# A vision transformer's layer: the norms' standardising and the values' copy move from VectorE to ScalarE, a bias column to GpSimd, and the order of steps is a new one

### What is the reference?

```python
def tok(images):
    tokens = concat([class_token, patches @ W_map.T + b_map]) + positional
    x = (tokens - mean) / sqrt(var + 1e-5) * ln_w + ln_b     # over the whole image
    q, k, v = per_head(x, Wq, bq), per_head(x, Wk, bk), per_head(x, Wv, bv)
    return tokens + softmax(q @ k.T / 4) @ v
def attn(x):
    q, k, v = split(x @ w_qkv)
    return (gelu(q) @ gelu((k.T @ v) / 4)) @ w_proj + b_proj
def ffn(x):                      # 16 experts, 4 of them picked in 2 of 4 groups, and a shared one
    c = gates(route(sigmoid(x @ router_w.T + router_b)))
    h = silu(x @ gWg + gbg) * (x @ gWu + gbu)
    return sum_e(c * (h @ gWd + gbd)) + (silu(x @ sWg + sbg) * (x @ sWu + sbu)) @ sWd + sbd
h = tok(x)
h = h + attn(layernorm(h))       # "ln2": over the 192 channels of each token
h = h + ffn(layernorm(h))        # "ln3"
```

### What was edited?

The second step of both layer norms, (x - mean) * rstd, was one DVE instruction for each token tile; it becomes an ACT activation Identity with scale rstd and bias -mean * rstd. The bias column is made by GpSimd with two more small operations behind rstd. The copy of the values from PSUM goes from DVE to ACT. Two waits guard buffers that ACT now reads (h1 and h2). ORDER_OF_STEPS is replaced as a whole.

```diff
--- before.py
+++ after.py
@@ -62,7 +62,7 @@
 
 PE_STAGES = dict(EM=1, MEAN=1, VAR=1, XT=2, Q=3, K=3, V=1, S1=6, MT=1, S2=6, PV=3, OT=2,
                  XT2=1, KV=2, LQ=1, KVT=1, GW=1, Y=1, XT3=1)
-MADE = dict(variance=2, ln2_rstd=RSQRT_STEPS, ln3_rstd=RSQRT_STEPS, tokens=2, neg_mean=3, rstd=RSQRT_STEPS, normed=1, x_high=1,
+MADE = dict(variance=2, ln2_rstd=RSQRT_STEPS + 2, ln3_rstd=RSQRT_STEPS + 2, tokens=2, neg_mean=3, rstd=RSQRT_STEPS, normed=1, x_high=1,
             x_low=1, x_turned=2, q_high=3, q_made=3, k_high=3, k_made=3,
             v_made=1, row_max=6, max_turned=1, probs=6, heads_out=3, recip=2,
             heads=2, h1=2, h1_biased=1, ln2=6, ln2_high=1, ln2_low=2, x2_turned=1, kv=2,
@@ -96,17 +96,17 @@
 
 
 ORDER_OF_STEPS = """
-    b.S2/2 b.S2/3 U/0 DN/12 b.S2/4 b.S2/5 G/1 SPLIT/0 a.XT2 ROUTE/2 b.PV/0 b.PV/2 a.N1 b.PV/1 ROUTE/3
-    U/1 a.KV/0 CT b.OT/0 CB/0 CB/1 CB/2 b.OT/1 a.XT G/2 DN/13 a.XT/1 a.KV/1 b.LN2S a.Q/0 a.Q/1 a.Q/2 U/2
-    b.EM a.K/0 SPLIT/1 a.XS b.LN2A b.EM_END G/3 DN/0 a.K/1 a.K/2 a.LQ CB/3 SPLIT/2 U/3 a.V a.KVT b.MEAN
-    G/4 a.S1/0 a.S1/1 DN/1 b.XT2 b.VAR SPLIT/3 U/4 b.KV/0 CB/4 b.KV/1 b.N1 G/5 CB/5 a.S1/2 a.S1/3 DN/2
-    CB/6 U/5 a.S1/4 SPLIT/4 b.XT G/6 b.XT/1 a.S1/5 b.Q/0 U/6 DN/3 a.KVM CB/7 SPLIT/5 a.MT b.Q/1 b.Q/2
-    b.LQ G/7 a.GW b.K/0 DN/4 U/7 SPLIT/6 b.K/1 b.K/2 b.KVT G/8 a.S2/0 SPLIT/7 CB/8 b.V U/8 a.Y a.S2/1
-    b.KVM G/9 a.LN3S CB/9 U/9 a.S2/2 SPLIT/8 b.S1/0 DN/5 a.S2/3 G/10 a.S2/4 a.S2/5 SPLIT/9 CB/10 U/10
-    G/11 b.S1/1 U/11 SPLIT/10 b.S1/2 a.PV/0 a.PV/1 G/12 b.S1/3 b.GW b.XS SPLIT/11 DN/6 a.LN3A U/12
-    b.S1/4 b.Y a.PV/2 b.S1/5 DN/7 b.LN3S G/13 a.OT/0 a.OT/1 b.LN3A CB/11 a.EM a.XT3 a.LN2S a.EM_END U/13
-    SPLIT/12 DN/8 b.XT3 b.MT a.MEAN DN/9 HL a.LN2A RT a.VAR SPLIT/13 ROUTE/0 DN/10 b.S2/0 b.S2/1 ROUTE/1
-    G/0 DN/11
+    a.MT SPLIT/5 G/7 b.Q/1 DN/3 b.Q/2 b.K/0 U/7 SPLIT/6 a.Y b.K/1 b.K/2 b.V G/8 b.KVT a.S2/0 SPLIT/7
+    CB/9 DN/4 U/8 G/9 a.S2/1 b.S1/0 SPLIT/8 b.KVM DN/5 CB/10 U/9 a.S2/2 b.S1/1 G/10 a.S2/3 a.PV/0 a.LN3S
+    U/10 SPLIT/9 b.S1/2 a.S2/4 DN/6 a.XS G/11 CB/11 b.S1/3 b.GW a.PV/1 U/11 b.S1/4 SPLIT/10 a.S2/5 DN/7
+    a.LN3A G/12 b.Y SPLIT/11 b.LN3S a.PV/2 U/12 b.S1/5 a.OT/0 a.OT/1 G/13 a.EM b.LN3A a.LN2S b.MT b.XS
+    SPLIT/12 a.XT3 a.EM_END U/13 b.XT3 HL DN/8 a.MEAN RT ROUTE/0 G/0 b.S2/0 DN/9 a.VAR b.S2/1 SPLIT/13
+    U/0 b.S2/2 b.S2/3 DN/10 a.N1 DN/11 b.S2/4 b.S2/5 ROUTE/1 DN/12 G/1 a.LN2A ROUTE/2 a.XT ROUTE/3
+    b.PV/0 b.PV/1 b.PV/2 SPLIT/0 U/1 CT DN/13 a.XT2 CB/0 a.XT/1 b.OT/0 b.OT/1 G/2 CB/1 CB/2 a.KV/0 a.Q/0
+    CB/3 a.Q/1 DN/0 b.LN2S a.KV/1 U/2 a.Q/2 SPLIT/1 a.K/0 a.K/1 b.EM CB/4 a.K/2 CB/5 G/3 b.LN2A a.V
+    b.EM_END SPLIT/2 a.LQ U/3 a.S1/0 DN/1 b.MEAN G/4 a.S1/1 U/4 b.XT2 b.VAR a.KVT SPLIT/3 G/5 CB/6
+    a.S1/2 a.KVM b.KV/0 CB/7 SPLIT/4 b.KV/1 U/5 b.N1 a.S1/3 b.LQ G/6 a.S1/4 b.XT b.XT/1 U/6 CB/8 a.S1/5
+    a.GW b.Q/0 DN/2
 """
 
 
@@ -250,6 +250,7 @@
 
         xs = norms(shared, "xs", [TR, 2, 6 * 64], F16)
         xt2 = shared("xt2", [128, 3, TC], F16)
+        shift = norms(two, "shift", [TR, 2])
         eps, exponent = sb("eps", [TR, 2]), sb("exponent", [TR, 2])
         work, work1 = norms(two, "work", [TR, 2]), two("work1", [TR, 1])
         kv, gkv, gw = two("kv", [TR, 4 * C + 64]), two("gkv", [128, C]), two("gw", [128, 2, 2, C], F16)
@@ -554,6 +555,8 @@
                 pool.drain()
 
                 pool.wait_ge(sem["heads"][a], nth("heads", i, t))
+                if later(i):
+                    pool.wait_ge(sem["ln2"][a], nth("ln2", i - 1, 5))
                 pool.wait_ge(sem["tokens"][a], nth("tokens", i))
                 nc.gpsimd.tensor_tensor(h1[a][:, t, :], tok[a][:, t, :], ms[a][:, t, :], ALU.add
                                         ).then_inc(sem["h1"][a], 1)
@@ -562,6 +565,12 @@
                 pool.drain()
                 pool.wait_ge(sem[name][a], nth(name, i, 3))
                 rsqrt(i, a, rs2[name][a], bna[name][a][:, :, 1], work[name][a], name + "_rstd")
+                pool.wait_ge(sem[name + "_rstd"][a], nth(name + "_rstd", i, 1))
+                nc.gpsimd.tensor_tensor(work[name][a][:, :], bna[name][a][:, :, 0], rs2[name][a][:, :], ALU.mult
+                                        ).then_inc(sem[name + "_rstd"][a], 1)
+                pool.wait_ge(sem[name + "_rstd"][a], nth(name + "_rstd", i, 2))
+                nc.gpsimd.tensor_scalar(shift[name][a][:, :], work[name][a][:, :], -1.0, None, ALU.mult
+                                        ).then_inc(sem[name + "_rstd"][a], 1)
 
             def lows_of_norm(i, a, name):
                 pool.drain()
@@ -681,6 +690,13 @@
                 nc.scalar.activation(ks[a][:, 2 * k:2 * k + 2, :], two_tiles(("K", a, k)), ACT.Copy
                                      ).then_inc(sem["k_high"][a], 1)
 
+            def values(i, a, k):
+                act.wait_ge(sem["V"][a], nth("V", i))
+                if later(i):
+                    act.wait_ge(sem["PV"][a], nth("PV", i - 1, 2))
+                nc.scalar.activation(vp[a][:, :, :, 0:16], ring_bank(("V", a, 0))[0:TR, 0:2 * C].rearrange(
+                    "p (t h d) -> p t h d", t=2, d=DH), ACT.Copy).then_inc(sem["v_made"][a], 1)
+
             def exponents(i, a, j):
                 act.wait_ge(sem["S2"][a], nth("S2", i, j))
 
@@ -702,6 +718,17 @@
 
             def highs_of_norm(i, a, name):
                 stage = {"ln2": "XT2", "ln3": "XT3"}[name]
+                src = h1[a] if name == "ln2" else h2[i % 2][a]
+                if name == "ln2":
+                    act.wait_ge(sem["h1"][a], nth("h1", i, 1))
+                else:
+                    act.wait_ge(sem["h2"][a], nth("h2", i))
+                act.wait_ge(sem[name + "_rstd"][a], nth(name + "_rstd", i, RSQRT_STEPS + 1))
+                if used(i, a):
+                    act.wait_ge(sem[name + "_low"][1 - a], nth(name + "_low", i - 1 + a, 1))
+                for t in range(2):
+                    nc.scalar.activation(xn[name][a][:, t, :], src[:, t, :], ACT.Identity, scale=rs2[name][a][:, t:t + 1],
+                                         bias=shift[name][a][:, t:t + 1]).then_inc(sem[name][a], 1)
                 act.wait_ge(sem[name][a], nth(name, i, 5))
                 if used(i, a):
                     act.wait_ge(sem[stage][1 - a], nth(stage, i - 1 + a))
@@ -804,7 +831,7 @@
                 nc.scalar.activation(hid[0:n, u % HID_SLOTS, 0, 0:FT], ub[u % 2][0:n, 0:FT], ACT.Copy
                                      ).then_inc(pair_sem["hidden_high"], 1)
 
-            walk(dict(MEAN=moments, N1=high_of_x, XT=x_out, Q=high_of_q, K=high_of_k, S2=exponents,
+            walk(dict(MEAN=moments, N1=high_of_x, XT=x_out, Q=high_of_q, K=high_of_k, V=values, S2=exponents,
                           PV=heads_out, LN2A=lambda i, a, k: highs_of_norm(i, a, "ln2"), XT2=x2_out,
                           KV=kv_out, LQ=gelu_q, KVT=gelu_kv, KVM=high_of_kv, GW=proj_high, XS=high_of_patches, LN3A=lambda i, a, k: highs_of_norm(i, a, "ln3"),
                           XT3=x3_out, ROUTE=router_exp, CT=gate_rows, G=gate, SPLIT=high_of_hidden))
@@ -911,11 +938,6 @@
                 nc.vector.scalar_tensor_tensor(out=tiles, in0=tiles, scalar=low_rows[:, 1:2], in1=two_tiles(("K", a, k)),
                                                op0=ALU.mult, op1=ALU.add).then_inc(sem["k_made"][a], 1)
 
-            def values(i, a, k):
-                dve.wait_ge(sem["V"][a], nth("V", i))
-                nc.vector.tensor_copy(vp[a][:, :, :, 0:16], ring_bank(("V", a, 0))[0:TR, 0:2 * C].rearrange(
-                    "p (t h d) -> p t h d", t=2, d=DH)).then_inc(sem["v_made"][a], 1)
-
             def row_max(i, a, j):
                 dve.wait_ge(sem["S1"][a], nth("S1", i, j))
                 nc.vector.tensor_reduce(mx[a][:, :, 2 * j:2 * j + 2].rearrange("p t y -> p y t"),
@@ -945,21 +967,9 @@
                 for t in range(2):
                     nc.vector.bn_aggr(bna[name][a][:, t, :], bns[name][a][:, t, :]).then_inc(sem[name][a], 1)
 
-            def standardise(i, a, src, name):
-
-                dve.wait_ge(sem[name + "_rstd"][a], nth(name + "_rstd", i, RSQRT_STEPS - 1))
-                if used(i, a):
-                    dve.wait_ge(sem[name + "_low"][1 - a], nth(name + "_low", i - 1 + a, 1))
-                for t in range(2):
-                    nc.vector.tensor_scalar(xn[name][a][:, t, :], src[a][:, t, :], bna[name][a][:, t, 0:1], rs2[name][a][:, t:t + 1],
-                                            ALU.subtract, ALU.mult).then_inc(sem[name][a], 1)
-
             def statistics2(i, a, k):
                 dve.wait_ge(sem["h1"][a], nth("h1", i, 1))
                 statistics(i, a, h1, "ln2")
-
-            def standardise2(i, a, k):
-                standardise(i, a, h1, "ln2")
 
             def proj_out(i, a, k):
                 dve.wait_ge(sem["proj_high"][a], nth("proj_high", i))
@@ -969,15 +979,14 @@
             def y_out(i, a, k):
                 dve.wait_ge(sem["Y"][a], nth("Y", i))
```

(11 more changed lines are left out.)

### What does the profiler show before the change?

How to read it: one execution, slowest core, us unless ns; L and a number is a source line. 1 busy time by engine, 2 the same in 40 slices (tenths; PEclk the granted TensorE clock), 3 DMA queues, 4 the chain that set the end, 5 groups by cost and what they waited for, 6 DMA issues and landing times.

```text
span 5011.1 us, 143158 instructions
## 1 busy us (share of the span) xinstructions
PE 4858.5 (97%) x51968; PEld 3727.1 (74%) x51968; DVE 4372.4 (87%) x9843; ACT 3327.4 (66%) x6657; POOL 2713.0 (54%) x3556
## 2 busy tenths in 40 slices
PE   2899999999999999999999999999999999999998
PEld 1677777777777777777777777777777777777776
DVE  5688888888888888888888889888889888888886
ACT  1666766667667667667667667667667667666664
POOL 1455555555555555555555555555555555555553
PEclk8899999999999999999999999999999999999999
DMA  2112211212212212212112112121122121122111
GB/s 89 38 50 58 56 48 55 61 46 59 61 45 59 59 47 59 59 47 59 58 48 59 54 52 59 49 57 58 50 58 58 49 58 56 46 58 59 46 45 48
DMA packets 240444, 272.72 MB, mean 54 GB/s; under 512 B 33153, under 2 KB 232584, under 8 KB 239496
## 3 DMA queue, kind: packets, MB, share of 16 engines
q1 hardware_dynamic: 239752, 263.57, 18.2%
HBM read 241.56 MB, written 21.27 MB: 52 GB/s over the span
## 4 chain that ended last, share of the span: by engine, by line
PE 90%; issue 3%; DVE 2%; ACT 2%; DMA 1%; POOLq 1%; SPq 0%; POOL 0%; ACTq 0%; DVEq 0%
PE bank_g L1142 16%; PE bank_u L1142 14%; PE ring L1142 7%; PE bank_d L1418 6%; PE ring L1268 6%; PE bank_d L1419 6%; PE bank_d L1420 6%; PE ring L1226 4%; PE ring L1252 4%; PE ring L1177 3%; PE ring L1198 3%; PE ring L1155 2%; PE ring L1156 2%; PE ring L1157 2%; PE ring L1324 2%
## 5 line engine op out<-in xcount | busy, mean ns | idle before, releaser
L619 POOL TENSOR_TENSOR hid<-ga,hid 128x394 f16<-128x394 f32 (+1 forms) x896 | 871.9, 973 | 902.7 <-ACT hid L804 801.9
L1418 PE MATMUL bank_d<-wd_high,hid 128*100 128x192 f16 (+1 forms) x3584 | 894.0, 249 | 0.0
L1419 PE MATMUL bank_d<-wd_low,hid 128*100 128x192 f16 (+1 forms) x3584 | 882.1, 246 | 0.0
L1420 PE MATMUL bank_d<-wd_high,hid 128*100 128x192 f16 (+1 forms) x3584 | 882.0, 246 | 0.0
L921 DVE TENSOR_REDUCE mx<-ring 100x4 f16<-100x788 f32 x768 | 740.1, 979 | 83.5 <-PE ring L1226 80.3
L1142 PE MATMUL bank_g<-xp,w_high 128*128 128x394 f16 x2688 | 746.4, 332 | 8.5 <-DVE ga L1088 7.7
L1142 PE MATMUL bank_u<-xp,w_high 128*128 128x394 f16 x2688 | 743.1, 331 | 0.5 <-DVE ga L1107 0.4
L692 ACT ACTIVATE probs<-ring 100x800 f32<-100x800 f32 x768 | 613.9, 835 | 193.4 <-PE ring L1252 184.0
L792 ACT ACTIVATE th<-bank_g,half_gbias 128x394 f32<-128x394 f32 (+1 forms) x896 | 523.3, 584 | 241.2 <-PE bank_g L1142 232.3
L1111 DVE SCALAR_TENSOR_TENSOR ga<-th,ga 128x394 f32<-128x394 f32 (+1 forms) x896 | 598.2, 668 | 30.8
L1142 PE MATMUL bank_g<-xp,w_low 128*128 128x394 f16 x1792 | 591.9, 330 | 0.0
(11 more groups left out here) (208 smaller groups left out, 12120.4 us busy)
## 6 DMA issues: line engine op xcount, KB each, us to landing
xin<-in_x SPq DMA_DIRECT2D x128, 600.0 KB, 4.7
cs<-gates_turned SPq DMA_DIRECT2D x512, 147.8 KB, 2.9
cs<-gates_turned SPq DMA_DIRECT2D x512, 98.5 KB, 2.8
cs<-gates_turned SPq DMA_DIRECT2D x512, 49.2 KB, 2.7
out<-res SPq DMA_DIRECT2D x64, 300.0 KB
qs<-mxt SPq DMA_DIRECT2D x256, 2.3 KB
probs<-in_w_split SPq DMA_DIRECT2D x1, 1728.0 KB, 7.4
gates_turned<-ct SPq DMA_DIRECT2D x64, 24.6 KB, 1.5
```

The lines of the kernel that those rows point to most:

```text
L619: nc.gpsimd.tensor_tensor(hid[0:n, u % HID_SLOTS, 1, 0:FT], ub[u % 2][0:n, 0:FT], hid[0:n, u % HID_SLOTS, 0, 0:FT], ALU.subtract).then_inc ...
L1418: mm(dst, high, wd_high[0:n, m, :], start=u == 0 and t == 0, stop=False)
L1419: mm(dst, high, wd_low[0:n, m, :], start=False, stop=False)
L1420: last = mm(dst, low, wd_high[0:n, m, :], start=False, stop=u == UNITS - 1 and t == 1)
```

### What were the times without the change?

| what | before |
|---|---|
| time, median of 3 runs | 5015.52 us (5015.01 to 5017.88) |
| the profiled execution's own time | 5012.88 us |
| its span | 5011.1 us |
| PE busy | 4858.5 us (97%) |
| PE weight loads busy | 3727.1 us (74%) |
| DVE busy | 4372.4 us (87%) |
| ACT busy | 3327.4 us (66%) |
| POOL busy | 2713.0 us (54%) |
| mean granted TensorE clock | 0.992 |
| PE's one wait at the start, for the first patches' low part | 79.4 us |

### Faster or slower?

The kernel now needs 1.1% more time.

The changed kernel takes 5067.9 us (median of 4 runs, 5066.29 to 5073.2) against 5015.67 us before (4 runs, 5015.01 to 5017.88): a ratio of 1.0107, 95% interval 1.0091 to 1.0123. It is 52 us slower; the forecast was 9 us faster.

What follows compares the result with a forecast made beforehand. The prediction took TensorE to bound the kernel: matmuls unchanged, perhaps 5 to 8 us net from stalls and 2 or 3 us from fewer turns, together some 9 us, so 5015.5 - 9 = 5006 us, range 4982 to 5032 us.

Steps and rivals of the forecast that it cites:

- TensorE bounds the kernel, and little can be won: Steady part, 2000 to 3000 us: PE busy 995.79 us, DVE 891.97; an order without stalls would win 4.2 us per 1000.
- the 20 us taken as the ceiling: Roughly 4700 us between start and end: an order without a single stall wins about 20 us, at 4.2 us per 1000.
- The sizes of the moved work: Normalisations and values' copy: DVE loses 302 us, ACT gets 241 us (171 and about 70), GpSimd 130 us.
- All three stay clearly below PE, and none of this work is PE's: DVE, ACT and GpSimd after the move: all less busy than PE, so matmuls unchanged; perhaps 5 to 8 us net won.
- VectorE's stalls, 8 us, mostly gone: PE's waits for DVE's gate products, 7.7 us in all: mostly gone once DVE is freed.
- The forecast's way to a slower end: ACT's in-order queue: serving norms delays second scores' exponentials, 0.2 us for each of 128 images (26 us), without gains 5041 us.
- Fewer turns between first and last step help by 2 or 3 us: Filling and draining: patches to last down projection span about 3.3 turns in place of 3.7, helping by 2 or 3 us.

### Why was the prediction wrong?

**The main cause.** The new order puts GpSimd's longest operation, the 2.46 us float16 remainder of a patch matrix, at the moment when VectorE multiplies the last unit's two gate factors. VectorE's product takes 2.55 us there in place of 0.57, in 61 of the 64 turns, once in each turn of the steady part. Behind it in VectorE's queue are the router's logits, behind these in ScalarE's queue the exponentials of the second scores, and TensorE finds the PSUM banks still unread: it stands idle 12.9 us of every 1000, where it was 4.2. With the two GpSimd jobs there exchanged, and all the moved work and the rest of the new order kept, the kernel took 5004.08 us in place of 5067.9, and the product 0.83 us; compared matmul by matmul, all but 0.02 us of the 1.04 us a turn between the two kernels is TensorE's one wait at these scores. With GpSimd's operation cut to 200 of 1200 columns for one image it took 5005.34 us. The same cut in the kernel before, for both images, gave 10 us only.

**TensorE bounds the kernel, and little can be won.** This held. TensorE's matmuls are unchanged, and with the meeting undone it was busy 999.52 us of 1000, so the 4.2 us per 1000 were nearly all won there. The same kernel was 9 us faster than the one before (5004.08 against 5013.09 beside it), which is less than the 20 us taken as the ceiling: in the profiled executions TensorE's idle time fell by 19.7 us, but its busy time, whose ends are modelled, grew by 8.7 us, and the sum had no term for that.

**The sizes of the moved work.** ScalarE's normalisations took 249 us, not the 171 estimated from a copy of 200 columns with constant scale and bias (334 ns); with scale and bias from a column for each partition, 192 columns take 535 ns. The copy took 62 us (forecast 70), GpSimd's two operations 108 us (forecast 130). None of these misses decided anything: ScalarE had these 311 us of new work in the two runs near 5005 us as well. The Trainium skill (ScalarE: Activation LUTs, What ACT_TABLE_LOAD costs) has 186 ns plus 0.833 ns a column, and about 93 ns for each such column operand; an estimate from it is 532 ns for this instruction, and the trace agrees with 535.

**"All three stay clearly below PE, and none of this work is PE's": VectorE, ScalarE and GpSimd keep free time, so the matmuls' time is unchanged and the stalls give 5 to 8 us net.** This is the step that failed. It took free time on each engine, summed over the span, as proof that the work would fit, and priced each instruction at its mean from the trace of before. But the duration of a VectorE instruction depends on what GpSimd does at that moment: with both changes VectorE's gate products took 127 us more in all, with no change to them, and the one that held up other queues 2.55 us. Nothing stood in the sum for such a meeting, although the trace before held a product of 1.13 us beside the same GpSimd operation. And VectorE, 84% busy, was late just where two other queues waited for it in turn: TensorE's wait for the exponentials grew by 40.7 us. The place decides, not the sum: with the moved work in the old order the products took 726.1 us, as long as in the changed kernel (725.1), one of them 1.78 us a turn, and TensorE lost nothing there: VectorE came to it sooner and was through no later than before.

**VectorE's stalls, 8 us, mostly gone.** They stayed (7.7 us before, 8.9 after). All 7 of these waits of TensorE for gate products lie in the last 100 us before and the last 102 us after, where the pipeline empties, so freeing VectorE in the steady part could not shorten them.

**The forecast's way to a slower end.** It named the wait that grew, TensorE's for the exponentials (from 20.9 to 61.6 us), and 5041 us for it, from a stall of 0.2 us for each image. The reason that it gave, that ScalarE would delay them by serving the norms in the same queue, was not the one. ScalarE was not full but waiting: it stood idle 1.61 us ahead of the router's exponential in the turn shown, 102 us in all, and 4.1 us in all once the two GpSimd jobs were exchanged.

**Fewer turns between first and last step help by 2 or 3 us.** Not borne out. Filling and draining together gained nothing: the span less 64 median turns is 172.7 us before and after, and 172.9 us with the two GpSimd jobs exchanged.

**Two halves are not a sum.** The moved work in the old order cost 30 us (5046.08); the new order without the moved work cost 147 us (5163.0), with TensorE waiting 76.3 us for the router's gates; both together cost 52, and both without the meeting win 9. Why the moved work costs 30 us in the old order was read from its trace and not tested: TensorE falls behind by 0.40 us a turn at the first scores, where the values' copy now waits on ScalarE behind a table load and a gelu (eight matmuls take 0.74 us in place of 0.54), and by 0.25 us where VectorE waits 2.06 us in place of 0.48 for an addition that stands behind GpSimd's two new operations; it gains 0.2 us elsewhere.

### What carries over to other kernels?

When GpSimd has a long operation on SBUF, place it by what VectorE does in those microseconds: beside VectorE's instructions with an input in PSUM and beside its sum over one SBUF tensor (0.55 us with it and without) it cost nothing here, while ahead of one with two SBUF inputs it cost that one 2.0 us in each turn, and the kernel 63 us in all. After a reordering, look at the longest instance of each VectorE group, not its mean, and at what is queued behind it; a held instruction with nothing urgent behind it (1.78 us, the moved work in the old order) cost nothing at its place. And an engine's free share says nothing about a short chain that crosses three in-order queues.

### What did the runs show of the hardware?

- VectorE's product of two SBUF tensors waits for a GpSimd operation that was there first, and is not merely slowed: it began at 2037.92, GpSimd ended at 2040.04, the product at 2040.47. Started 0.40 us ahead of GpSimd's end, it took 0.83 us, and 0.71 us ahead, in the kernel before, 1.13 us. In every meeting with this long operation, in these and the other traces, it ended 0.42 or 0.43 us after GpSimd, whether it had been held for 0.3 or for 2 us.
- The other way round GpSimd is held: its remainder of a unit's hidden values (128x394) took 1.26 us when VectorE's product had started 0.10 us ahead of it, where the median is 0.94 us.
- One SBUF tensor is no safe sign. In the kernel before, VectorE's standardising (one SBUF tensor, with the mean and 1/std as columns) was held too: the pair of them took 1.25 us when GpSimd's 0.93 us operation had started 0.09 us ahead, and 0.66 us with GpSimd idle. The change took this work off VectorE.

```profile
2040.90 0.93 POOL L619 TENSOR_TENSOR hid<-ga,hid 64x394 f16<-64x394 f32 x1 [1.71 <-ACT hid L804]
...
2040.99 1.25 DVE L954 TENSOR_SCALAR xn_ln_<-h,bna_ln,rs_ln 100x192 f32<-100x192 f32 x2
...
2019.90 0.66 DVE L954 TENSOR_SCALAR xn_ln_<-h,bna_ln,rs_ln 100x192 f32<-100x192 f32 x2
```

- The products whose other input is in PSUM were not held: 0.62 and 0.63 us wholly inside the same GpSimd operation. The Trainium skill (SBUF — State Buffer, Who interferes with whom) says that a VectorE instruction with two SBUF inputs contends with a GpSimd instruction that reads SBUF, that one with at most one SBUF input does not (outside the two-port modes), and that whoever comes first holds the shared ports for the whole instruction; the trace agrees on each point, though whether the standardising above ran in such a mode no run here shows.
- Taking one path of a late queue away shows the next one: with the exponentials ahead of the router in ScalarE's queue, the product still took 2.55 us and TensorE waited 0.55 us a turn at another PSUM bank, for 5052.54 us.
